# An attention and mixture-of-experts block: the first stage in another order, with its stores, fills and transfers moved between queues

## The chip, the core and the metric

The kernel runs on one core of a Trainium2 chip. The metric is the device time of one execution in microseconds (us). A core has five engines, each with a queue of its own that it works through in order: TensorE (PE in the profile; PEld is its weight load), VectorE (DVE), ScalarE (ACT), GpSimd (POOL) and SyncE (SP). They meet only at semaphores. SyncE, ScalarE and GpSimd can also issue transfers (DMAs), which 16 DMA engines carry out.

## What is computed

The input is 4 batches of 512 tokens with 256 features. The reference, cut to what matters here:

```python
mod = (silu(c) @ wmod).reshape(4, 6, 1, -1)          # sa, ca, ga, sb, cb, gb for each batch
h = layernorm(x) * (1 + ca) + sa
q, k, v = h @ Wq.T, h @ Wk.T, h @ Wv.T               # 32 score maps of width 8, two a head; 16 key maps
probs = softmax(q * D**-0.5 @ k.T + causal_mask)     # for every batch and map, 512 x 512
attn = (probs[:, :, 0] - lam * probs[:, :, 1]) @ v   # two maps of a head, one minus lam times the other
x = x + ga * ((rmsnorm(attn) * g * const) @ Wo.T)    # the size of ga and gb is at least 0.25
h = layernorm(x) * (1 + cb) + sb
x = x + gb * (shared_ffn(h) + top2_of_8_experts(h))
```

## The kernel before

The program has three parts. The first stage prepares: layer norm of each batch (`norm1(b)`, VectorE, with a root on GpSimd), transposes of the tokens (`turn_tokens`), modulation by scale and shift on ScalarE (`modulate1`), and the projections to Q, K and V (`project(b)`). It goes over the 4 batches, two buffers each.

The scores are computed with bf16 products of full accuracy. So Q and K of a batch are split into three bf16 parts each: ScalarE copies part 0 out of PSUM, VectorE takes the rest (`qk_rest`), ScalarE copies part 1, VectorE subtracts it and has part 2 (semaphores `part1`, `rest1`, `part2`, `part3`). SyncE stores the parts of batch `b` to memory (`store(b)`: six transfers of 128 KB for Q, three for K) and loads them back by groups (`load(g, u)`) in a layout in which one product of 72 rows sums all part pairs. There are 32 groups: 8 of each batch, 4 maps in each.

For each group, `row_scores(k, g, ...)` makes the scores with the queries on the partitions, in six steps k = 0 to 5, and VectorE takes the largest of each row (`reduce(k, g)`, six reductions); `split_max` splits these into three bf16 parts, `turn_max` transposes them, ScalarE keeps them (`keep_max`) and SyncE sends them into the last rows of the group's operand (`send_max`, 12 KB). With these rows the scores with the keys on the partitions come out less their maximum (`scores`), so that ScalarE's exponentials need nothing more.

The second part is a loop of 32 turns, one for each group (four to a round, `UNROLL`). Turn g does the scores and exponentials of group g, the products with V of group g-1 (`weigh`), and the row scores and maxima of group g+2; its maxima for group g+1 are sent in the middle of the turn, and the load of group g+3 is issued at its start. Groups 0 and 1 have no turn ahead of them: their row scores are done between the projections and the loop.

The six modulation sections come in two ways. Two (`sa`, `ca`) are made as columns before the first projection. The other four are made as rows (`modulation_rows`) after the last projection; VectorE floors two of them (`signed_floor`), and SyncE writes them to `mod_rows`, broadcasts them to all partitions (`ga_bc`, `sb_bc`, `cb_bc`, `gb_bc`) and writes `gb` to `h2_rows`. These transfers stand in SyncE's queue after `send_max(0, 0, 0)` and ahead of turn 0's `load` and `send_max`.

The third part is the output product, the second norm, the routing and the experts. At its head VectorE does the residual and norm of batch 0 (`residual(0)`) and then reads the heads of the last group (`weighted(31)`, semaphore `heads_read`); TensorE waits for that ahead of `output(1)`.

Besides, SyncE issues the weights of the shared expert (`weights(0)`, five transfers, 1 MB) as the first thing after x, and GpSimd fills `k_x` (four buffers of 75 rows) and `v_all` between the roots of norm 1 and norm 2.

The order of each engine is written out by hand. All functions are closures of one function, `build`; the lines that matter are named in the rows.

Of the kernel before, what the change touches and what calls it, by code (L numbers as in the profile page):

```python
# [43 lines left out]
NSTORE = 3 * NPART  # L44
UNROLL = 4
SEC_SA, SEC_CA, SEC_GA, SEC_SB, SEC_CB, SEC_GB = range(6)
# [19 lines left out]
def build(nc, x, wqkv, wo, gcol, lam4, cT, wmod, wr, wff, sel, out):  # L66
# [12 lines left out]
    with ctx:  # L79
# [91 lines left out]
        aT = [sb(f"aT{i}", [P, KT, T], f32, turning) for i in range(2)]  # L171
        turning.close()
# [32 lines left out]
        max_T = [sb(f"max_T{i}", [NPART * GM, T], bf16, during) for i in range(2)]  # L205
        mx = sb("mx", [P, NB, GM], f32, during)
        mx_rest = sb("mx_rest", [P, NB, GM], f32, during)
        mx_part = sb("mx_part", [P, NB, NPART, GM], bf16, during)
# [40 lines left out]
        stored = [sem(f"stored{b}") for b in range(B)]  # L249
        qk_in = [sem(f"qk_in{u}") for u in range(UNROLL)]  # L250
# [26 lines left out]
        def t_bank(b):  # L277

            return 0 if b % 2 == 0 else 6

# [7 lines left out]
        def pair(k):  # L288
            return 4 + 2 * (k % 2)
# [32 lines left out]
        def _(sp):  # L322
# [18 lines left out]
            weights(0)  # L341

            def store(b):
# [6 lines left out]
                for j in range(NPART):  # L350
                    sp.dma_start(k_parts[b * KVH:(b + 1) * KVH, j].rearrange("g d c t -> g d (c t)"),
                                 qk_part[b % 2][:, 2, j, :]).then_inc(stored[b], 16)
# [23 lines left out]
            sp.dma_start(mod_rows.rearrange("b (s e) -> b s e", e=E), mod_sb[:, :, :]).then_inc(rows_out, 16)  # L376
            sp.wait_ge(rows_out, 16)
            sp.dma_start(ga_bc[:, :, :], mod_rows[:, 0:E].unsqueeze(0).broadcast_to([P, B, E])).then_inc(ga_in, 16)
            sp.dma_start(sb_bc[:, :, :], mod_rows[:, E:2 * E].unsqueeze(0).broadcast_to([P, B, E])).then_inc(sb_in, 16)
# [7 lines left out]
            def turn(n, u, first, last):  # L387
                g = n * UNROLL + u
                if not (last and u + 3 >= UNROLL):
                    if not (first and u == 0):  # L390
                        sp.wait_ge(score_done, 10 * g)
                    load(g + 3, (u + 3) % UNROLL)
# [1137 lines left out]
```

## Time and profile before

| | |
|---|---|
| runs | median 710.51 us of 3 (709.85 to 710.72) |
| profiled execution | 712.41 us, of which the span of the core's instructions is 710.6 us |
| mean granted clock of TensorE | 0.933 of full speed (2.4 GHz; the lower level, 0.50, is 1.2 GHz) |
| TensorE busy | 625.3 us, 88% of the span |
| VectorE busy | 435.6 us, 61% |
| ScalarE busy | 320.5 us, 45% |
| GpSimd busy | 270.7 us, 38% |

Shares are means over parts with different limits. An engine's idle time costs something only where it stands on the chain of work that ends last; so a stretch is read by what ended each wait in it.

### The profile page before, as it was taken

Reading aid. Unit: us, or ns where it says so; the run is one execution under the profiler, and the core shown is the slowest. Engines: PE = TensorE matmul, PEld = TensorE weight load, DVE = VectorE, ACT = ScalarE, POOL = GpSimd, SP = SyncE. Lnnn points to the kernel's source line nnn. Section 1 sums busy time; section 2 is a strip of 40 time slices with the busy share of each in tenths; the row PEclk is TensorE's granted clock in tenths of the full one; section 3 lists DMA queues with packets and bytes.
Section 4 is the critical chain, followed back from the end, with each engine's and each line's share of the span. In section 5 each row is a group of like instructions: output and inputs, shape, how many; then the busy total and the mean of one; then the engine's idle time right before and its main releaser. Section 6 shows DMA issues by size and latency. Waiting matters only on the chain.

```text
span 710.6 us, 11839 instructions
## 1 busy us (share of the span) xinstructions
PE 625.3 (88%) x4125; PEld 386.0 (54%) x4125; DVE 435.6 (61%) x995; ACT 320.5 (45%) x590; POOL 270.7 (38%) x421
## 2 busy tenths in 40 slices
PE   2793767999999999999999876498999999999992
PEld 2451332544545544454454466376777677777772
DVE  5552852889898888888887668637222232223326
ACT  0351033777777777777777511132222232223230
POOL 5200010555555555555555630011334444444422
PEclk9997655999999999999999988599999999999997
DMA  9034281111111111111110069920112222223229
GB/s 299 13 115 160 79 235 43 53 53 51 51 52 45 50 45 50 51 53 52 53 53 2 2 152 269 216 39 9 44 54 94 89 92 89 92 89 104 86 72 303
DMA packets 56410, 63.13 MB, mean 89 GB/s; under 512 B 15316, under 2 KB 47452, under 8 KB 56353
## 3 DMA queue, kind: packets, MB, share of 16 engines
q1 hardware_dynamic: 47840, 43.43, 21.6%
q0 software_dynamic: 4992, 14.47, 6.6%
q10 hardware_dynamic: 3520, 4.49, 1.8%
q8 instruction: 35, 0.57, 0.3%
q14 instruction: 23, 0.18, 0.1%
HBM read 46.73 MB, written 16.15 MB: 88 GB/s over the span
## 4 chain that ended last, share of the span: by engine, by line
PE 71%; DVE 15%; DMA 6%; SPq 4%; issue 2%; ACT 1%; POOL 1%; DVEq 0%; ACTq 0%; POOLq 0%
PE ps L839 48%; PE ps L890 11%; DVE mx L1241 5%; PE ps L1068 2%; PE ps L896 2%; PE ps L1046 2%; DMA k_parts<-qk_part 1%; PE ps L863 1%; DVE xn L1160 1%; DMA gb_bc<-mod_rows 1%; SPq L348 1%; DVE bst L1136 1%; DMA q_x<-max_T 1%; DVE xn L1152 1%; DVE xn L1156 1%
## 5 line engine op out<-in xcount | busy, mean ns | idle before, releaser
L637 ACT ACTIVATE probs<-ps 128x512 f32<-128x512 f32 x320 | 185.8, 595 | 88.4 <-PE ps L839 79.0
L1241 DVE TENSOR_REDUCE mx<-ps 128x4 f32<-128x512 f32 (+2 forms) x192 | 192.1, 1041 | 44.4 <-PE ps L839 44.4
L839 PE MATMUL ps<-q_x,k_x 75*128 75x384 bf16 (+3 forms) x512 | 120.0, 309 | 11.3 <-DMA q_x<-max_T 10.4
L839 PE MATMUL ps<-k_x,q_x 72*128 72x384 bf16 (+3 forms) x512 | 107.2, 313 | 3.4 <-DVE mx L1241 1.2
L839 PE MATMUL ps<-w_all,hT 128*128 x312 | 96.2, 450 | 0.0
L890 PE MATMUL ps<-probs,v_all 128*32 128x512 f32 (+3 forms) x1024 | 90.1, 449 | 0.0
L508 POOL TENSOR_TENSOR o_ss<-o_ss,minus_half 128x8 f32<-128x8 f32 x32 | 52.5, 1641 | 79.8 <-DVE o_ss L1279 79.8
L502 POOL TENSOR_SCALAR_AFFINE_SELECT probs<-probs 128x512 f32<-128x512 f32 x128 | 78.7, 625 | 0.0
L724 ACT ACTIVATE sil<-ps 128x341 f32<-128x341 f32 x55 | 25.1, 457 | 105.3 <-PE ps L839 105.3
L559 POOL DMA_INDIRECT y_rows<-y_sb,to_row x39 | 39.0, 1001 | 82.3 <-DVE y_sb L1448 82.3
L839 PEld LDWEIGHTS ps<-q_x,k_x 75*128 75x128 bf16 x512 | 39.8, 99 | 54.0 <-ACT probs L637 32.5
L839 PEld LDWEIGHTS ps<-w_all,hT 128*128 128x128 f32 x312 | 56.2, 190 | 22.8
L499 POOL TENSOR_TENSOR pace<-minus_half 1x1 f32<-1x1 f32 x96 | 17.6, 183 | 131.1 <-ACT probs L637 131.1
L1448 DVE SCALAR_TENSOR_TENSOR y_sb<-ps,gate,rows 128x256 f32<-128x256 f32 x39 | 18.9, 484 | 78.0 <-PE ps L839 78.0
L839 PEld LDWEIGHTS ps<-k_x,q_x 72*128 72x128 bf16 x512 | 40.9, 101 | 44.5 <-issue 15.9
L1431 DVE TENSOR_TENSOR hh<-ps,sil 128x341 f32<-128x341 f32 x55 | 28.3, 515 | 56.2 <-PE ps L839 56.2
L839 PE MATMUL ps<-mask_ts,ident_b 128*128 128x128 bf16 (+2 forms) x352 | 62.5, 252 | 0.0
L839 PE MATMUL ps<-w_all,hid 114*128 (+1 forms) x234 | 57.1, 380 | 0.0
L730 ACT ACTIVATE hid<-ps 114x384 f32<-114x384 f32 x55 | 27.0, 491 | 62.8 <-PE ps L1068 62.8
L839 PEld LDWEIGHTS ps<-mask_ts,ident_b 128*128 128x128 bf16 x352 | 35.8, 102 | 27.0 <-issue 3.7
L890 PEld LDWEIGHTS ps<-probs,v_all 128*32 128x32 f32 x1024 | 23.8, 109 | 36.9 <-issue 27.3
L839 PEld LDWEIGHTS ps<-w_all,hid 114*128 114x128 f32 (+1 forms) x234 | 41.4, 190 | 4.1
(167 smaller groups left out, 794.0 us busy)
## 6 DMA issues: line engine op xcount, KB each, us to landing
q_x<-q_parts SPq DMA_DIRECT2D x32, 288.0 KB
k_x<-k_parts SPq DMA_DIRECT2D x32, 144.0 KB
y_in<-y_rows SPq DMA_DIRECT2D x8, 512.0 KB, 7.4
w_all<-wff_in SPq DMA_DIRECT2D x13, 256.0 KB
q_parts<-qk_part SPq DMA_DIRECT2D x24, 128.0 KB
w_all<-wff_in SPq DMA_DIRECT2D x8, 336.0 KB
x_sb<-x_in SPq DMA_DIRECT2D x4, 512.0 KB, 7.2
h_rows<-gb_bc SPq DMA_DIRECT2D x4, 512.0 KB, 6.3
```

Source lines behind the costliest of these rows:

```text
L499: pool.tensor_tensor(pace[:, u, stage:stage + 1], minus_half[0:1, 0, 0:1], minus_half[0:1, 0, 0:1], ALU.mult)
L502: pool.affine_select(out=blocks, in_=blocks, compare_op=ALU.is_ge, fill=0.0, base=0, pattern=[[0, GM], [1, P]], channel_multiplier=-1).the ...
L508: pool.tensor_tensor(o_ss[:, :, :], o_ss[:, :, :], minus_half[:, :, 0:2], ALU.pow).then_inc(rooted, 1)
L559: pool.indirect_dma_start(out=y_rows, out_offset=bass.IndirectOffsetOnAxis(to_row[:, j:j + 1], 0), in_=y_sb[i % 3][:, :], in_offset=None, ...
L637: act.activation(probs[par][:, k, :], bank(ring(f"S{k}")), ACT.Exp).then_inc(exp_done, 1)
L724: act.activation(sil[:, :], bank(1, slice(0, HID)), ACT.Silu).then_inc(sil_done, 1)
L730: act.activation(hid[0:HC, :, :], ps[0:HC, 3, 0:NHC * P].rearrange("p (c t) -> p c t", t=P), ACT.Copy).then_inc(hid_done, 1)
L839: return pe.matmul(o, lhsT, rhs, start=start, stop=stop, skip_group_check=True)
L890: last = pe.matmul(ps[32 * c:32 * c + 32, ACC, n * P:T], v_all[:, g, n, :], src, start=n == 0, stop=n == 2, skip_group_check=True)
L1241: return dve.tensor_reduce(mx[:, n, c], src, AX.X, ALU.max).then_inc(max_done, 1)
L1431: dve.tensor_tensor(hh[:, :], bank(2, slice(0, HID)), sil[:, :], ALU.mult).then_inc(hh_done, 1)
L1448: dve.scalar_tensor_tensor(y_sb[i % 3][:, :], bank(4, slice(0, E)), gate[:, 0:1], mine[:, E:2 * E], ALU.mult, ALU.mult).then_inc(y_scaled, 1)
```

## The change

- The row scores of groups 0 and 1 are done inside the projections of batches 2 and 3, at fixed places: after the first half of Q, after Q, after K, and after the first, third and last quarter of V. Both groups use PSUM banks 6 and 7 only, so each step waits for the reduction of the step before it. VectorE's splits and reductions alternate in a fixed order.
- `turn_tokens(b + 1)` goes between K and V of batch b, always into banks 0 and 1; `norm1(b + 2)` goes ahead of the last split of batch b. The buffers of the maxima get other space, free at that time.
- `modulation_rows` and its copy go ahead of the first projection; the floor of the rows goes after the maxima of group 1.
- GpSimd stores the three K parts of each batch; SyncE keeps the six of Q. SyncE's waits for stores of batches 1 to 3 move to the first load that needs them, and ScalarE gets one in turn 1.
- The transfers of the modulation rows go behind the sends of turns 1, 2 and 3, and `weights(0)` behind that of turn 5.
- VectorE does the fills, ahead of its first norm, and only of what is read: 16 of 32 columns of `v_all`, rows 64 to 74 of `k_x`.
- TensorE's wait for the last `heads_read` moves from ahead of `output(1)` into `logits(0)`.

The core of the diff:

```diff
-        def pair(k):
-            return 4 + 2 * (k % 2)
+        def pair(k, g):
+            return 6 if g < 2 else 4 + 2 * (k % 2)
...
-            weights(0)
...
             store(0)
             sp.wait_ge(kones_set, UNROLL)
             sp.wait_ge(stored[0], 16 * NSTORE)
+            sp.wait_ge(stored_k[0], 16 * NPART)
             for g in range(3):
                 load(g, g)
-            for b in range(1, B):
-                store(b)
-            for b in range(1, B):
-                sp.wait_ge(stored[b], 16 * NSTORE)
+            store(1)
+            store(2)
             send_max(0, 0, 0)
-            sp.wait_ge(rows_ready, 1)
...
+            store(3)
...
                 if not (last and u == UNROLL - 1):
                     send_max(g + 1, (u + 1) % UNROLL, (u + 1) % 2)
+                if 1 <= g <= 3:
+                    modulation_out(g - 1)
+                if g == 5:
+                    weights(0)
...
-            for u in range(UNROLL):
-                pool.memset(k_x[u][:, :, :], 1.0).then_inc(kones_set, 1)
-            own.link(pool.memset(v_all[:, :, :, :], 0.0))
-            pool.memset(v_all[:, :, :, VD:VD + 1], 1.0).then_inc(v_set, 1)
+            def store_keys(b):
+                pool.wait_ge(part3, b + 1)
+                for j in range(NPART):
+                    pool.dma_start(k_parts[b * KVH:(b + 1) * KVH, j].rearrange("g d c t -> g d (c t)"),
+                                   qk_part[b % 2][:, 2, j, :]).then_inc(stored_k[b], 16)
+            root(2, var1, rstd1)
+            store_keys(0)
+            root(3, var1, rstd1)
...
             def project(b):
...
+                def rows(k):
+                    g = b - 2
+                    if g < 0:
+                        return
+                    if k == 0:
+                        pe.wait_ge(qk_in[g], 32)
+                        if g == 0:
+                            pe.wait_ge(rows_kept, 1)
+                    if g or k:
+                        pe.wait_ge(max_done, 6 * g + k)
+                    row_scores(k, g, g)
...
+                    if t == 0:
+                        rows(0)
+                        if b == B - 1:
+                            turn_max(0, 0)
                 last.then_inc(q_mm, 1)
+                rows(1)
...
                 last.then_inc(k_mm, 1)
+                rows(2)
+                if b + 1 < B:
+                    turn_tokens(b + 1)
...
+                    if n == 0:
+                        rows(3)
+                    if n == 2:
+                        rows(4)
                 last.then_inc(v_mm, 1)
+                rows(5)
...
+            pe.wait_ge(wmod_rest_in, 16)
+            modulation_rows()
+            pe.wait_ge(mod_ready, 1)
             for b in range(B):
-                if b + 1 < B:
-                    turn_tokens(b + 1)
                 project(b)
...
+                else:
+                    pe.wait_ge(heads_read, GROUPS)
...
-            pe.wait_ge(heads_read, GROUPS)
             for slot in range(1, B + 2):
...
+            dve.memset(v_all[:, :, :, VD + 1:2 * VD], 0.0)
+            own.link(dve.memset(v_all[:, :, :, VD:VD + 1], 1.0))
+            dve.engine_nop().then_inc(v_set, 1)
+            for u in range(UNROLL):
+                dve.memset(k_x[u][HALF:QKMROWS, :, :], 1.0).then_inc(kones_set, 1)
             norm1(0)
...
+            for b in range(B):
+                g = b - 2
+                if b < 2:
+                    split_first(b, 0)
+                    split_first(b, 1)
+                    norm1(b + 2)
+                    split_last(b)
+                    continue
+                reduce(0, g)
+                split_first(b, 0)
+                reduce(1, g)
+                split_first(b, 1)
+                reduce(2, g)
+                split_last(b)
+                for k in range(3, 6):
+                    reduce(k, g)
+                split_max(g, g > 0)
```

## Rows read from the trace of the kernel before

**Rows 1.** Stages (us): busy time and count by engine, clock, DMA share, GB/s.
```profile
89.80:101.10 11.30, 11.16 (x50) 5.82 (x48) 7.75 (x12) 5.69 (x11) 2.12 (x5) 0.50 0.77 228
101.10:111.40 10.30, 0.01 (x1) 0.01 (x1) 1.86 (x5) 0.49 (x1) 0.76 (x2) 0.50 0.71 190
111.40:125.30 13.90, 13.84 (x84) 5.84 (x84) 5.31 (x6) 6.84 (x12) 2.11 (x5) 0.65 0.06 22
125.30:399.70 274.40, 270.29 (x2442) 135.18 (x2442) 238.51 (x497) 206.83 (x361) 147.88 (x271) 1.00 0.15 46
```

**Rows 2.** The chain that ended last, 84 to 126 us: start, length, what.
```profile
88.66 9.20 DMA gb_bc<-mod_rows
...
103.85 7.49 DMA q_x<-max_T
```

**Rows 3.** Timeline, 0 to 48 us: start, length, engine, line, operation, [idle before].
```profile
11.56 3.41 PE L752 MATMUL ps<-sc,wmod_sb 128*128 128x4 f32 x16
...
14.46 8.18 DVE L1160 TENSOR_SCALAR xn<-x_sb,bmv,rstd 128x256 f32<-128x256 f32 x4 [1.13 <-POOL rstd L469]
17.94 3.51 POOL L476 MEMSET v_all<- 128x4096 f32 x1
...
26.18 1.38 DVE L1160 TENSOR_SCALAR xn<-x_sb,bmv,rstd 128x256 f32<-128x256 f32 x4 [1.20 <-POOL rstd L469]
...
34.66 3.60 PE L788 MATMUL ps<-hT,wqkv_sb 128*128 128x512 f32 x8
...
37.77 3.85 SPq L348 DMA_DIRECT2D q_parts<-qk_part  x6
```

**Rows 4.** The chain that ended last, 0 to 60 us.
```profile
43.01 3.00 DMA k_parts<-qk_part
```

**Rows 5.** Timeline, 48 to 90 us.
```profile
69.70 5.39 PE L762 MATMUL ps<-wmod_sb,sc 128*4 128x512 f32 x8 [11.46 <-DVE qk_rest L1204]
...
82.36 0.41 DVE L1127 TENSOR_SCALAR mod_sg<-mod_sb 4x512 f32<-4x512 f32 x1
...
84.68 0.28 DVE L1305 TENSOR_SCALAR mod_sb<-mod_sb 4x256 f32<-4x256 f32 x1
```

**Rows 6.** Costliest groups of instructions: count, busy us, mean ns, idle before.
```profile
L1241 DVE TENSOR_REDUCE mx<-ps 128x4 f32<-128x512 f32 (+2 forms) x192 | 192.1, 1041 | 44.4 <-PE ps L839 44.4
...
L559 POOL DMA_INDIRECT y_rows<-y_sb,to_row x39 | 39.0, 1001 | 82.3 <-DVE y_sb L1448 82.3
```

**Rows 7.** DMA issues of the whole span: queue, count, median us to landing.
```profile
y_rows<-y_sb,to_row POOLq DMA_INDIRECT x39, 2.4
```

**Rows 8.** Timeline of SyncE's queue, 155 to 175 us (a turn's load).
```profile
161.84 0.69 SPq L356 DMA_DIRECT2D q_x<-q_parts  x1
```

**Rows 9.** One microsecond of the same turn; last columns: clock, DMA, GB/s.
```profile
169.00:170.00 1.00, 1.00 (x10) 0.46 (x6) 0.90 (x2) 0.84 (x2) 0.00 (x1) 1.00 0.00 0
```

**Rows 10.** Groups of instructions by shape, 24 to 58 us.
```profile
L1206 DVE TENSOR_TENSOR qk_part<-qk_rest,qk_part 128x1536 bf16<-128x1536 f32 x3 | 5.3, 1758 | 6.5 <-ACT qk_part L620 6.5
L604 ACT ACTIVATE hT<-ps,modc 128x512 f32<-128x512 f32 x7 | 5.1, 771 | 0.2 <-PE ps L776 0.2
L620 ACT ACTIVATE qk_part<-qk_rest 128x1536 bf16<-128x1536 f32 x3 | 4.4, 1478 | 1.6 <-DVE qk_rest L1204 1.6
L1201 DVE SCALAR_TENSOR_TENSOR qk_rest<-ps,qk_part 128x1024 f32<-128x1024 f32 x3 | 3.7, 1223 | 5.6 <-ACT qk_part L612 5.6
```

**Rows 11.** Stretches of 2 us with a change of the granted clock.
```profile
80.00:82.00 2.00, 0.08 (x2) 0.00 (x0) 1.93 (x4) 0.00 (x0) 0.00 (x0) 0.54 0.10 36
...
120.00:122.00 2.00, 2.00 (x24) 0.91 (x16) 0.47 (x1) 0.84 (x2) 0.00 (x0) 0.72 0.04 12
```

**Rows 12.** Timeline, 397 to 446 us.
```profile
411.81 5.12 PE L832 MATMUL ps<-wo_ga,aT 128*128 128x256 f32 x16 [4.11 <-DVE o_w L1262]
...
421.04 5.39 PE L832 MATMUL ps<-wo_ga,aT 128*128 128x256 f32 x16
...
429.04 1.22 DVE L1224 TENSOR_TENSOR x_sb<-ps,x_sb 128x1024 f32<-128x1024 f32 x1
```

More of the change, by code:

```diff
@@ L171, in build @@
         aT = [sb(f"aT{i}", [P, KT, T], f32, turning) for i in range(2)]
+        max_T = [sb(f"max_T{i}", [NPART * GM, T], bf16, turning) for i in range(2)]
+        mx = sb("mx", [P, NB, GM], f32, turning)
+        mx_rest = sb("mx_rest", [P, NB, GM], f32, turning)
+        mx_part = sb("mx_part", [P, NB, NPART, GM], bf16, turning)
         turning.close()
@@ L249, in build @@
         stored = [sem(f"stored{b}") for b in range(B)]
+        stored_k = [sem(f"stored_k{b}") for b in range(B)]
         qk_in = [sem(f"qk_in{u}") for u in range(UNROLL)]
@@ L660, in turn @@
                     act.wait_ge(av_done, 3 * g - 3)
+                if first and u == 1:
+                    for b in (B - 2, B - 1):
+                        act.wait_ge(stored[b], 16 * NSTORE)
+                        act.wait_ge(stored_k[b], 16 * NPART)
                 for k in range(4):
@@ L768, in _, with mm, row_scores, turn_max @@
             pe.wait_ge(consts, 7)
+            def mm(o, lhsT, rhs, start, stop):
+                return pe.matmul(o, lhsT, rhs, start=start, stop=stop, skip_group_check=True)
+            def row_scores(k, g, u):
+                n = 0 if k == 0 else 1 if k == 1 else 2 + (k - 2) // 2
+                maps = range(GM) if k < 2 else range(2 * (k % 2), 2 * (k % 2) + 2)
+                each = (1, 2, 1, 1)[n] if n else 4
+                cols = (n + 1) * P
+                for m, c in enumerate(maps):
+                    o = ps[:, pair(k, g) + m // each, (m % each) * cols:(m % each + 1) * cols]
+                    mm(o, q_x[u][0:QKROWS, c, n * P:(n + 1) * P], k_x[u][0:QKROWS, c // 2, 0:cols],
+                       m % each == 0, False)
+                for h in range(len(maps) // each):
+                    o = ps[:, pair(k, g) + h, 0:each * cols].rearrange("p (m s) -> p m s", m=each)[:, :, n * P:cols]
+                    last = mm(o, ident_b[:, :], mask_ts[:, :].unsqueeze(1).broadcast_to([P, each, P]), False, True)
+                last.then_inc(rowscore_done, 1)
+            def turn_max(g, u):
+                pe.wait_ge(max_parts, g + 1)
+                o = bank(ring("MT")).bitcast(bf16)
+                for n in range(NB):
+                    last = pe.transpose(o[0:NPART * GM, n * P:(n + 1) * P],
+                                        mx_part[:, n, :, :].rearrange("p i c -> p (i c)"), ident_b[:, :])
+                last.then_inc(max_t, 1)
             def turn_tokens(b):
                 pe.wait_ge(xn_ready, NB * b + NB)
-                if b >= 2:
-                    pe.wait_ge(hT_ready, KT * (b - 1))
+                if b:
+                    pe.wait_ge(hT_ready, KT * b)
                 for kt in range(KT):
                     for n in range(NB):
-                        last = pe.transpose(bank(t_bank(b) + kt, slice(n * P, (n + 1) * P)),
+                        last = pe.transpose(bank(kt, slice(n * P, (n + 1) * P)),
                                             xn[b % 2][:, n, kt * P:(kt + 1) * P], ident[:, :])
```

192 lines of the change are left out of this document (78 added, 114 removed).

## The prediction

> **What bounds the kernel now.** I read the table of stages first, then the chain of waits of the first 126 us, then the timeline of that stretch, and last the chain around 400 us. The table [rows 1] shows a long even stretch, 125.3 to 399.7 us, in which TensorE is busy 270 of 274 us at full clock: thirty turns of 9.15 us, none touched by the change. Ahead of it lie 125 us in which little of that kind happens. Turn 0 takes 89.8 to 101.1 at a granted clock of 0.50. Then TensorE does nothing for 10.3 us. Turn 1 takes 111.4 to 125.3, mostly at half clock too. The chain [rows 2] says what it waited for: SyncE had the four broadcasts of the modulation rows to issue (the last landed after 9.20 us) and four writes of h2_rows behind them, and only then the small transfer of the row maxima for turn 1, which needed 7.49 us. So everything is read as one landmark, the end of turn 1, now 125.3; what it moves, the end moves, plus one edit near 400 us.
>
> **Up to the first projection.** The second layer norm's scaling took 8.18 us, the same four operations later 1.38 [rows 3]. Beside the long one lie GpSimd's fills. The Trainium skill, "SBUF — State Buffer", section "SBUF: two separate sides", has VectorE and GpSimd take one port pair by an exclusive lock; by that rule the fills are the cause, and the trace agrees (8.18 against 1.38 us). With the fills gone the modulation columns are ready at 14.46 + 1.38 + 0.4 = 16.2 instead of 22.9. VectorE's fills cover 1,920 + 128 elements of v_all and 4 x 1,024 of k_x per partition: at GpSimd's rate (4,096 in 3.51 us) 5.3 us, against about 4.3 us in which VectorE waits for x. That is 1.0 us late at most and nothing at least; I take nothing.
>
> But TensorE now does the modulation rows before the first projection: after the columns end at 15.0 [rows 3] come 5.39 us [rows 5], so it starts at 20.4 instead of 24.6. Bounds: 3.4 us if all eight run at the pace of the warm projection (eight in 3.60), 6.8 at half that pace. Gain at this point 4.2.
>
> **To the first load.** From the first projection to the end of the split of batch 0 took 13.2 us before. Now the third norm stands ahead of the last step: Q 3.6, copy 1.0 (two thirds of a copy of 1,536 columns, 1.48), split 1.2 and, for half the columns, 0.7, norm about 4.6 (the scaling 1.38; statistics and root 3.2, from the first norm's 5.1 to 8.3 us), last step 1.76 [rows 3, 10]: 12.9, so 33.4 (with the waits between) instead of 37.8. Then SyncE issues six stores in 3.85 and the last lands 3.00 after its issue [rows 3, 4]: 40.3. GpSimd's three go beside them: its DMA instructions take 1.00 each and land 2.4 after issue [rows 6, 7], so about 5.5, hidden under SyncE's 6.85. Before, the loads were issued at 46.1 (43.01 + 3.00, and a little). A load pair issued at 161.8 has landed when the DMA engines fall silent at 169 at the latest [rows 8, 9]; I take 6.7, so group 0 is in SBUF at about 47.
>
> **The new wait.** Projections 0 and 1 are done at 36.3. The first half of Q of batch 2 ends at 38. Then TensorE stands at the row scores of group 0 until 47: 9 us in which the second half of Q, the K and V projections, ScalarE's copies and VectorE's splits all wait, since TensorE runs in order. Before, nothing here waited for a load.
>
> **Projections 2 and 3 with row scores.** From 47 on two banks serve all six steps, so each score waits for the reduction before it, and VectorE takes the six reductions (1.04 each [rows 6]) and three splits in a fixed order. Batch 2: first score 1.0, half of Q 3.4 (at half clock, from 3.60 for both halves), copy 1.0, split 1.2, a reduction 1.0, a score 0.9, the tokens' transposes 1.0, ScalarE's modulation 1.5 (two of 0.77) and copy 1.48, last split 1.76, then reduction, score, reduction, score 4.2 [rows 6, 10]: 18.4 us, and 1.6 for some thirty hand-overs of 0.05, to 67. The scores and transposes, 0.9 to 1.0, are estimates from row scores beside the 1.04 of their reductions. Batch 3 the same with both halves of Q ahead (3.4, and 2.6 between the two clocks) and without the modulation and the tokens' transposes: 18.5 with the maxima's transposes, to 86 with the last reductions' hand-overs. Turn 0 begins at 86 instead of 89.8. That is all that interleaving itself gives. If TensorE were at full clock all through, 4 us less.
>
> **Turns 0 and 1.** Turn 0's scores need the maxima of group 0, sent at 72: landed. Turn 0 took 11.3 at half clock; VectorE now has the last maxima and the five small modulation operations (82.36 to 84.96 before [rows 5]: 2.6 us) just ahead of its reductions, half hidden: 12.7, to 98.7. The maxima for turn 1 are sent at about 92 with only a load ahead of them in SyncE's queue, landed by 96. So the 10.3 us of waiting are gone. Turn 1 took 13.9 after an idle start; between that and 9.15 I take 11.5: its end is at 110.2 instead of 125.3. **Gain 15.1.**
>
> **Later turns.** In turns 1 to 3 the modulation transfers follow the send of each turn; the 9.20 and the h2_rows writes then lie ahead of the next send, as before 7.49 us lay ahead of one. That send has some 4.5 us to spare in a turn, so 0 to 3 us are lost; I take 1. The shared expert's weights, five issues at the 0.64 us of a store [rows 3], 3.2 us, stand in turn 5 behind its send and ahead of the next load; SyncE's own three issues of a turn, at 0.7 to 0.8 each, leave it over 6 us, so they are hidden. If an issue took twice as long they would still fit. Nobody reads these weights before the last stage. ScalarE's new wait in turn 1 is for stores that landed near 89: nothing.
>
> **Near 400 us.** The wait for the heads' read is moved from ahead of the output product of batch 1 to the first logits. That product ran at 411.8 for 5.12 us after a wait of 4.11; now it can start at 407.7 and end at 412.8, and VectorE turns to residual 1 at 413.1 instead of 417.0. Behind it the next product still starts at 421.0, for it waits for GpSimd's scaled weights and ScalarE's copy, and takes 5.39, to 426.4 [rows 12]; residual 2, at 429.0 before, follows it at 426.5. That leaves 2.5 of the 3.9 us.
>
> **Sum.** 15.1 - 1 + 2.5 = 16.6. The profiled execution took 712.4 for a span of 710.6, the runs a median of 710.5: 694 for a run.
>
> **A rule that speaks against it.** Storing keys from GpSimd costs nothing above. The Trainium skill, "SBUF — State Buffer", the box on the trap in which VectorE blocks DMA, says that descriptors of a GpSimd DMA can't be written while VectorE holds the shared pair. By that the three stores would stretch over the norm beside them. No row before has such a store beside VectorE work of this kind.
>
> **Rivals.**
> - *The clock stays up.* The granted clock was full in the projections, fell when TensorE then stood idle, rose again, and fell at 80 us, when row scores with waits between them ended; it came back within 120 to 122, in turn 1 [rows 11]. The first speaks for a fall during the new wait, the second for another in the interleaved part, and so against this rival. If neither: batches 2 and 3 lose 4 us, turn 0 takes about 9.5, turn 1 9.5: end of turn 1 at 101, time 685.
> - *The clock comes back late.* Turn 1 runs as before at 13.9, and the sends wait 3 us: 699; with the two batches wholly at half clock (5 more), 704. For it: turn 0 was busy 11.16 of 11.30 us and did not raise it [rows 1].
> - *GpSimd's stores land late.* Each us beyond 1.4 moves the load, the new wait and all behind it one for one. At 5 us late (each descriptor run waiting for a VectorE operation of 1 to 1.8 us), 698 to 699; at 15 the change would do nothing in effect.
> - *Slower: the turns run on at half clock.* Without the 10 us pause the clock may stay low beyond turn 1. TensorE's 9.0 us of work a turn (270 over thirty) would be 18: 9 us per turn. From the second such turn the gain is gone; three give 721. Against it: the attention products of turn 1 did raise it before.
>
> **How the numbers follow.** Forecast 0.50; clock up 0.15; clock late 0.16; stores late 0.09; slower 0.07; gains that cancel 0.03. A measurement of this kernel tells about 0.2% (1.4 us) from no change. Faster by more 0.90, within 0.03, slower 0.07. The likeliest case alone spans 689 to 699 (the bounds 3.4 to 6.8 on the modulation rows, 0 to 1 on the fills, 0 to 3 on the sends, 9.15 to 13.9 on turn 1). The range takes in clock up, clock late and late stores: 683 to 706.
>
> **What would show it.** Right: the second scaling at 1.4 us; first projection at 20 to 21; loads issued at 40; TensorE idle about 38 to 47 before the first row scores, and a fall of the clock there; turn 0 at 84 to 88; no pause of over 2 us before turn 1; end of turn 1 at 108 to 113; the output product of batch 1 ahead of the read of the last heads. Wrong: a load that lands before 43 or after 51, a clock of 1.00 through 50 to 100 us, a 0.50 beyond 120, or a pause of several us ahead of turns 2 to 5 or 7, where the moved transfers lie.

## The result, and the profile after

The changed kernel took 704.24 us (median of five runs, 701.95 to 706.18) against 709.85 (709.57 to 710.72) for the kernel before, run beside it: a ratio of 0.9912, interval 0.9892 to 0.9933. It is faster, by 5.6 us where 16.6 were forecast. The profiled execution is the slowest of the five, 706.18 for a span of 704.4.

The table of stages of the changed kernel answers to [rows 1]. Its columns are those of [rows 1]; the five stretches are turn 0, turn 1, turns 2 and 3, turn 4, and turn 5.

```profile
88.70:100.50 11.80, 11.39 (x50) 5.76 (x48) 10.19 (x16) 5.71 (x11) 2.24 (x5) 0.50 0.26 89
100.50:113.40 12.90, 12.83 (x84) 5.56 (x83) 7.09 (x11) 7.17 (x13) 2.88 (x7) 0.69 0.12 38
113.40:131.80 18.40, 18.27 (x167) 9.18 (x165) 16.34 (x35) 13.76 (x25) 9.80 (x18) 1.00 0.56 165
131.80:146.70 14.90, 12.59 (x85) 5.67 (x84) 8.50 (x18) 7.09 (x13) 4.92 (x9) 0.77 0.57 172
146.70:156.00 9.30, 9.24 (x85) 4.62 (x83) 8.27 (x18) 6.98 (x13) 4.88 (x9) 1.00 0.51 145
```

The 10.3 us without work ahead of turn 1 are gone, and turn 1 ends at 113.4 and not at 125.3: 11.9 us gained. Then turn 4 takes 14.9 us where 9.25 is the pace of its neighbours. TensorE is idle for 2.3 us in it, and the granted clock is 0.77 in the mean: 5.6 us are given back. Six of its microseconds ran wholly at the lower clock:

```profile
136.00:142.00 6.00, 6.00 (x35) 2.46 (x34) 1.92 (x2) 2.72 (x5) 2.21 (x4) 0.50 0.60 149
```

The chain of waits (start, us, what) of the changed kernel says for what:

```profile
126.08 0.59 ACT max_T L617
126.70 7.41 DMA q_x<-max_T
134.11 0.05 issue
134.16 0.39 PE ps L784
```

It is a wait as in [rows 2] again, 7.49 us there, three turns later: the small transfer of the maxima was sent while large ones were still moving. SyncE's queue (start, us to issue) says which. Before, these were the four writes of h2_rows (h_rows in the profile; 512 KB each), which wait for the last broadcast, and a load behind them:

```profile
97.87 3.37 SPq L384 DMA_DIRECT2D h_rows<-gb_bc  x4
```

In the changed kernel they are the four broadcasts, 512 KB each, issued in turn 2. The last of them landed at 130.43, when SyncE could issue the writes, 3.7 us before the maxima landed:

```profile
118.25 0.43 SPq L376 DMA_DIRECT2D ga_bc<-mod_rows  x1
...
119.81 1.50 SPq L376 DMA_DIRECT2D gb_bc<-mod_rows  x1
...
130.43 3.39 SPq L381 DMA_DIRECT2D h_rows<-gb_bc  x4
```

What is left of the lead, 6.3 us at the end of turn 5, is nearly the whole difference of the spans (6.2).

The timeline of VectorE and TensorE in the first 24 us of the changed kernel (start, us, engine, line, operation) answers to [rows 3]:

```profile
1.26 1.66 DVE L1199 MEMSET v_all<- 128x1920 f32 x1 [1.26 <-PEq L1572]
...
3.47 0.91 DVE L1203 MEMSET k_x<- 11x1024 bf16 x1 [0.32 <-DVE v_all L1200]
...
6.69 0.91 DVE L1203 MEMSET k_x<- 11x1024 bf16 x1 [0.16 <-issue]
...
7.63 1.41 DVE L1168 BATCH_NORM_STATS2 bst<-x_sb 128x6 f32<-128x256 f32 x4
...
16.97 1.38 DVE L1192 TENSOR_SCALAR xn<-x_sb,bmv,rstd 128x256 f32<-128x256 f32 x4 [1.13 <-POOL rstd L473]
...
17.43 6.45 PE L775 MATMUL ps<-wmod_sb,sc 128*4 128x512 f32 x8
...
23.81 3.70 PE L842 MATMUL ps<-hT,wqkv_sb 128*128 128x512 f32 x8
```

The scaling of the second norm fell from 8.18 to 1.38, as forecast. But the fills end only at 7.60, the norm behind them starts 2.5 us later than before, and the modulation rows take 6.45. The first projection starts at 23.8, 0.8 us earlier than before and not 4.2. In the chain, load 0 is issued at 43.76, its keys land 7.83 after their issue, and the first row scores start:

```profile
40.06 3.64 DMA q_parts<-qk_part
43.69 0.02 SPq L360
43.72 0.05 issue
43.76 0.88 SPq L348
44.65 0.05 issue
44.70 7.83 DMA k_x<-k_parts
52.52 0.05 issue
52.57 1.03 PE ps L784 x5
```

### The profile page after: what moved, and what is told of

It is laid out like the page before. It is cut to its first block, busy times and chain, and to the rows that moved or that the text cites. A ratio compares the mean times of both kernels' runs of the same rounds, so it can differ in the third digit from the quotient of the medians.

```text
span 704.4 us, 11844 instructions
## 1 busy us (share of the span) xinstructions
PE 626.6 (89%) x4125; PEld 385.5 (55%) x4125; DVE 434.9 (62%) x1001; ACT 320.3 (45%) x590; POOL 271.1 (38%) x427
## 4 chain that ended last, share of the span: by engine, by line
PE 73%; DVE 12%; SPq 6%; DMA 4%; issue 2%; ACT 2%; POOL 1%; DVEq 0%; POOLq 0%; ACTq 0%
PE ps L784 50%; PE ps L929 11%; DVE mx L1262 5%; SPq L329 3%; PE ps L1101 2%; SPq L336 2%; PE ps L935 2%; PE ps L1079 2%; PE ps L842 2%; PE ps L806 1%; DMA k_x<-k_parts 1%; DMA q_x<-max_T 1%; PE ps L775 1%; DVE qk_part L1248 1%; DMA rows<-h_rows 1%
## 5 line engine op out<-in xcount | busy, mean ns | idle before, releaser
L784 PE MATMUL ps<-k_x,q_x 72*128 72x384 bf16 (+3 forms) x512 | 107.2, 313 | 22.6 <-DMA k_x<-k_parts 11.1
L516 POOL TENSOR_TENSOR o_ss<-o_ss,minus_half 128x8 f32<-128x8 f32 x32 | 52.5, 1642 | 79.8 <-DVE o_ss L1334 79.8
L1480 DVE TENSOR_TENSOR hh<-ps,sil 128x341 f32<-128x341 f32 x55 | 28.3, 515 | 60.6 <-PE ps L784 60.6
L507 POOL TENSOR_TENSOR pace<-minus_half 1x1 f32<-1x1 f32 x96 | 17.7, 184 | 78.6 <-ACT probs L657 78.6
```

The source lines that it names most:

```text
L516: pool.tensor_tensor(o_ss[:, :, :], o_ss[:, :, :], minus_half[:, :, 0:2], ALU.pow).then_inc(rooted, 1)
L784: return pe.matmul(o, lhsT, rhs, start=start, stop=stop, skip_group_check=True)
L1480: dve.tensor_tensor(hh[:, :], bank(2, slice(0, HID)), sil[:, :], ALU.mult).then_inc(hh_done, 1)
```

## Experiments

Theory after the result: the transfers of the modulation rows were moved, not removed, and hold up turn 4 in place of turn 1; the fills and the modulation rows keep the first projection late; and the edit near 400 us gave nothing. The rivals were that the maxima are late for another reason, that the lead is lost to the clock whatever the order, and that the parts of the first stage are worth what was forecast. All medians below stand beside runs of the kernel before on the same chip (708.9 to 711.1 us there), and ratios are to those. The expectations' 704.2 is the changed kernel's own median. Where two kernels are compared in us, their profiles are meant, or the text says medians. In this section and the last a turn starts with its first exponential, and it ends with the start of its last transpose of the heads, 0.3 us ahead of the bounds in the tables.

**The transfers spread over turns 1 to 9** (the changed kernel otherwise).
```
-    if 1 <= g <= 3: modulation_out(g - 1)
+    if 1 <= g <= 9: modulation_out(g - 1)  # rows; 4 broadcasts, one a turn; 4 writes, one a turn
-    if g == 5: weights(0)
+    if g == 10: weights(0)
```


> The changed kernel, with its modulation transfers spread further: the rows go out in turn 1 as before, then one broadcast in each of turns 2 to 5, one write of h2_rows in each of turns 6 to 9, and the shared expert's weights in turn 10. Theory A (the bytes of four broadcasts, issued together in turn 2, stand in SyncE's queue ahead of the next maxima): the chain shows no DMA wait of 7.41 us ahead of turn 4, TensorE is not idle there for 2.26 us, its granted clock stays at 1.00 through turns 4 and 5, and the end of turn 5 comes 4 to 5 us earlier (155.9 becomes about 151); the whole is 698.5 to 700.5 us against the changed kernel's 704.2. Theory B (the maxima are late for another reason, such as the load ahead of them or SyncE's own wait): the idle time stays and the time is within 1 us of 704.2. Theory C (the gap goes, but the end is set by SyncE's weight transfers of the tail in absolute time): turn 5 ends earlier and the whole stays within 1 us of 704.2.

696.59 us (694.68 to 697.13), ratio 0.9805 (0.9765 to 0.9845). Theory A, with a time below its range. Turns 2 and 3, and 4 and 5, of this kernel (columns as in [rows 1]):

```profile
109.30:127.80 18.50, 18.37 (x167) 9.25 (x166) 16.44 (x35) 13.86 (x25) 9.83 (x18) 1.00 0.35 104
127.80:146.30 18.50, 18.37 (x167) 9.25 (x166) 16.45 (x35) 13.86 (x25) 9.78 (x18) 1.00 0.36 109
```

No idle time, full clock, 9.25 us a turn. Of the 9.7 us that turn 5 ended earlier in the two profiles, 5.6 are this. The other 4.1 lay at the end of turn 1 already, where the two kernels still issue the same work. So of the 7.6 us by medians, 5.6 are seen in turn 4, and the rest is not traced.

**The fills behind the copy of the modulation columns** (the changed kernel otherwise).
```
-dve.memset(v_all ...); 4 x dve.memset(k_x ...); norm1(0)
+norm1(0) ... dve.engine_nop().then_inc(mod_ready, 1); dve.memset(v_all ...); 4 x dve.memset(k_x ...)
```


> The changed kernel, with VectorE's fills of v_all and k_x moved from ahead of the first norm to behind the copy of the modulation columns. Theory A (the fills stand on the path to the first projection): the first norm starts at about 1.3 us and not 7.6, the columns and the first projection come 2 to 3 us earlier, load 0 too, and the whole is 701 to 702.5 us against 704.2. Theory B (the norm is bounded by the arrival of x, not by the fills): the first projection moves by less than 1 us and the time stays within 1 us. Theory C (the lead is lost again ahead of turn 0, since the wait for load 0 is set by other things): the first projection is earlier, turn 0 starts within 1 us of 88.7.

699.95 us (697.0 to 703.32), ratio 0.9843 (0.9801 to 0.9885). Theory A: the first norm starts at 5.02 (not at 1.3, for it waits for x), the first projection at 19.9, the first row score at 48.8, and turn 1 ends at 106.7, not 113.1. But the maxima were then waited for ahead of turn 4 (6.11 us) and again ahead of turn 5 (7.69), and 8.2 us went there.

**The modulation rows between projections 1 and 2** (the changed kernel otherwise).
```
-modulation_rows(); for b in range(B): project(b)
+for b in range(B):
+    if b == 2: modulation_rows()
+    project(b)
```


> The changed kernel, with the four matmuls of the modulation rows (6.45 us on TensorE) moved from ahead of the first projection to between the second and the third, where TensorE was idle for 11 us until load 0 landed; ScalarE copies them there. Theory A (they lie on the path to the first projection): the first projection starts 4 to 6 us earlier, the split of batch 0 and load 0 as much, the idle time before the row scores falls from 11 to about 5 us, turn 0 starts 4 to 6 us earlier, and the whole is 698.5 to 700.5 us against 704.2. Theory B (the first projection waits for VectorE's copy of the columns and ScalarE's modulation of batch 0 nearly as long): the first projection gains under 2 us and the whole under 2 us.

703.45 us (698.83 to 706.23), ratio 0.9906 (0.9872 to 0.9939): by the time theory B, by the trace neither. The first projection starts 3.5 us earlier, at 20.3, but its eight matmuls take 5.20 us, not 3.7. The first row score comes 2.8 us earlier, the end of turn 1 4.5. Ahead of turn 4 the maxima take 8.49 us, and 7.5 us go there.

**The transfers ahead of turn 0 again** (the changed kernel otherwise).
```
+for step in range(3): modulation_out(step)
 for u in range(UNROLL): turn(0, u, True, False)
...
-    if 1 <= g <= 3: modulation_out(g - 1)
```


> The changed kernel, with one part undone: the modulation's rows, its four broadcasts and the four writes of h2_rows are issued at one stretch ahead of turn 0, as in the kernel before (the shared expert's weights stay in turn 5). Theory A (2 MB of broadcasts delay whatever maxima stand behind them, wherever they are put): the wait of about 7.5 us for the maxima comes back ahead of turn 1, with a slow clock behind it, and the one ahead of turn 4 goes; the whole is 1 to 4 us slower than the changed kernel, 705 to 708. Theory B (the move of the transfers was worth the whole pause that it removed, 7.5 us and more): 711 to 715 us, no faster than the kernel before. Theory C (no net worth): within 0.7 us of 704.2.

720.6 us (717.81 to 722.33), ratio 1.0153 (1.0111 to 1.0196): worse than either theory, and slower than the kernel before. Its chain has both transfers of [rows 2], with the next load's two issues between, each 1.2 us:

```profile
96.30 10.69 DMA gb_bc<-mod_rows
...
110.41 1.24 SPq L348
111.66 0.04 issue
111.70 1.23 SPq L350
112.93 0.04 issue
112.98 7.59 DMA q_x<-max_T
```

Turn 1 ends at 131.4. The kernel before issued its four broadcasts from 86.72 on, over 3 us ahead of turn 0; here the rows are ready later, and they go out from 94.78 on, 6 us into it.

**The same spreading in the kernel before**, with nothing else of the change.
```
-4 broadcasts and 4 writes of h2_rows ahead of turn 0
+in turns 2 to 9, one each: if 2 <= g <= 9: modulation_out(g - 1)
```


> The kernel before, with one edit: its modulation rows still go out ahead of turn 0, but the four broadcasts go one in each of turns 2 to 5 and the four writes of h2_rows one in each of turns 6 to 9. Nothing else of the change is in it. Theory A (the pause of the transfers ahead of turn 1 and the slow clock behind it are most of what the first stage can give back): turn 1 ends at 113 to 116 us and not at 125, no later turn is held up, and the whole is 698 to 701 us, so that the other parts of the change are worth 2 to 4 us together (the changed kernel with the same spreading took 696.6). Theory B (the new order of the projections and row scores is worth what the prediction gave it, 3 us at turn 0, and the fills and stores more): 702 us or more.

696.34 us (696.14 to 697.24), ratio 0.9810 (0.9769 to 0.9850). Theory A, and more so: this one edit gives what the whole change and the spreading give together. Turn 0 and turn 1:

```profile
89.00:100.20 11.20, 11.20 (x49) 5.74 (x46) 7.64 (x12) 5.82 (x11) 2.12 (x5) 0.50 0.03 11
100.20:110.90 10.70, 10.63 (x84) 4.90 (x83) 7.06 (x11) 7.05 (x13) 2.88 (x7) 0.85 0.15 45
```

Turn 1 ends at 110.6 where it ended at 125.0.

**The edit near 400 us alone**, in the kernel before.
```
-pe.wait_ge(heads_read, GROUPS)          # ahead of the output projections
 def logits(b):
+    if not b: pe.wait_ge(heads_read, GROUPS)
```


> The kernel before, with one edit: TensorE's wait for VectorE's last reading of the heads moves from ahead of the output projections to ahead of the first router logits. Theory A (as predicted, this is worth 2.5 us, for the chain of residuals ends earlier): 706 to 707.5 us. Theory B (the end of this stage is set by SyncE, which issues the weights of the eight experts until it can send the first shared rows): output(1) runs 4 us earlier, the shared rows are issued within 1 us of where they were, and the whole stays within 1 us of the kernel before.

710.59 us (707.98 to 713.01), ratio 1.0017 (0.9992 to 1.0041): no gain, and the reason is neither of the two. The chain:

```profile
418.82 3.58 PE ps L1019 x16
422.40 6.44 PE ps L832 x16
428.87 1.24 DVE x_sb L1225
```

Output product 2 now follows the first logits and takes 6.44 us, so residual 2 starts at 428.9, as before (429.04 in [rows 12]). With product 1 done early, TensorE stood idle for 6.3 us ahead of these logits; the granted clock behind it was 0.50 in the logits, which took 3.58 and not 1.95, and 0.56 in product 2, against 0.68 before. The first rows were sent at 455.55, before at 455.71.

**Row scores behind all projections**, then **the same on two pairs of banks** (both on the changed kernel with spread transfers).
```
-rows(0) ... rows(5) between the products of project(2), project(3)
+for g in range(2): for k in range(6): row_scores(k, g, g)     # after project(3)
```
```
-return 6 if g < 2 else 4 + 2 * (k % 2)      # pair(k, g)
+return 4 + 2 * (k % 2)      # and a score waits for the reduction of the last but one
```


> The changed kernel with the modulation transfers spread (696.6 us), and with the row scores of groups 0 and 1 taken out from between the projections of batches 2 and 3: they follow all four projections, as in the kernel before. Theory A (interleaving gives nothing, for TensorE then waits 11 us for load 0 in the third projection, and the row scores that were to fill gaps run in that order anyway): turn 0 starts within 1.5 us of where it did, the whole is 695 to 698.5 us. Theory B (interleaving saves the 3 us or more that the prediction gave it): 699.5 us or more. Theory C (it costs, since the load's wait holds up the projections too): 694 us or less.

> The kernel of the run before it (the changed kernel, transfers spread, row scores behind all projections, 706.2 us), with one edit: the row scores of groups 0 and 1 again change between two pairs of banks, as in the kernel before, where the changed kernel gives them one pair, since the projections hold the other. Theory A (it was the single pair that cost: with it every row score waits for the reduction of the one before, 28.4 us for twelve against 15.5 us with two pairs): the twelve take 15 to 17 us, turn 0 starts at 84 to 86 us and not at 97, the whole is 691 to 696 us, as fast as the interleaved order or faster. Theory B (the order itself cost the 10 us): 702 us or more.

706.21 us (702.5 to 709.91), ratio 0.9943 (0.9904 to 0.9983) on one pair; 693.92 (692.9 to 697.22), 0.9771 (0.9712 to 0.9830) on two. The first run alone would have said that interleaving saves 10 us. The second shows that it was the pair. The stretch of the twelve row scores, first on one pair, then on two:

```profile
68.60:97.10 28.50, 15.08 (x60) 6.51 (x61) 13.70 (x17) 0.63 (x2) 1.77 (x3) 0.50 0.20 58
```
```profile
68.10:85.20 17.10, 13.90 (x60) 7.06 (x61) 13.43 (x17) 0.60 (x2) 1.77 (x3) 0.50 0.32 92
```

TensorE's 14 to 15 us and VectorE's 13.5 run one behind the other on one pair, beside each other on two. Against the fair form the interleaving gains nothing: 696.59 with it, 693.92 without, intervals that overlap.

**The keys' stores on SyncE again** (the changed kernel with spread transfers).
```
+for j in range(NPART): sp.dma_start(k_parts[...], qk_part[b % 2][:, 2, j, :])   # in store(b)
-pool.dma_start(k_parts[...], ...)
```


> The changed kernel with the modulation transfers spread (696.6 us), with one part undone: the three stores of k of each batch are issued by SyncE behind its six of q, as in the kernel before, and not by GpSimd. Theory A (a second queue saves the issue of three stores, 0.60 to 0.67 us each, ahead of load 0, and as much in each later batch): load 0 is issued about 2 us later, turn 0 starts 1 to 3 us later, the whole is 698 to 700 us. Theory B (the issue is hidden, since the stores of q are as long in landing): within 1 us of 696.6.

697.93 us (695.79 to 698.74), ratio 0.9802 (0.9747 to 0.9857) against 0.9805: not told apart. The profile's turn 0 starts 2.5 us later than with GpSimd's stores, but no later than in the changed kernel itself (89.3), and 1.3 of the 2.5 stand in the modulation rows, ahead of the stores (6.24 and 4.98). The second queue is worth at most about a microsecond or two.

**Spread transfers, late fills and late rows together.**
```
+ the edits of the first three experiments
```


> Three edits of the changed kernel together: the modulation transfers spread over turns 1 to 9, VectorE's fills behind the copy of the modulation columns, and the matmuls of the modulation rows between the second and the third projection. Alone they gave 7.6, 4.3 and 0.8 us; the last two lost most of their lead again in the wait ahead of turn 4, which the first takes away. Theory A (each lead at the end of turn 1, 6.4 and 4.5 us in the profiles, is kept once that wait is gone): turn 1 ends at 100 to 104 us, the whole is 688 to 692 us. Theory B (the leads of the fills and of the rows are one and the same, since load 0 or the slow clock sets the end of turn 1): turn 1 ends at 106 to 109 us, the whole is 694 to 697 us.

695.47 us (693.76 to 696.16), ratio 0.9787 (0.9746 to 0.9828): theory B. The first projection starts 4.7 us earlier than with spreading alone (17.7 and 22.4), but takes 5.93 us and not 3.63; the split of batch 0 is 2.5 us earlier, and load 0 takes 8.19 us to land, not 6.82. The first row score is left with 0.8 us.

**The last split ahead of the norm, with interleaved and with separate row scores.**
```
-norm1(b + 2); split_last(b)
+split_last(b); norm1(b + 2)          # batches 0 and 1; GpSimd: store_keys(b) ahead of root(b + 2)
```
```
 store(0)
+store(1)                              # only with separate row scores
 ... for g in range(3): load(g, g)
-store(1)
```


> Five edits of the changed kernel, with its interleaved row scores kept: the modulation transfers spread, the fills behind the columns, the modulation rows between the second and the third projection (these three together took 695.5 us), and the last step of the split of batches 0 and 1 ahead of the first norm of batches 2 and 3, with GpSimd's stores of k ahead of its roots in the same way. Theory A (load 0 is late because the split of batch 0 stands behind a norm on VectorE): the split ends at 27.5 to 29 us and not at 31.1, load 0 lands 2 to 4 us earlier than 49.3, turn 0 starts 2 to 3 us earlier than 85.5, the whole is 692 to 694 us. Theory B (the landing is set by the queue and the loads behind it): the split is earlier, load 0 lands within 1 us of 49.3, the whole is 694.5 to 697 us.

> The same five edits, but with the row scores behind all projections on two pairs of banks, and with the stores of batch 1 issued ahead of the first three loads (they stood behind them, and the projection of batch 3 waited 9.3 us for them to land). Theory A (what sets turn 0 is the order of SyncE's queue: with the stores first, the projections end at 55 to 60 us and the row scores, 15.5 us for twelve, start at once, the loads having landed): turn 0 starts at 72 to 77 us, 8 to 12 us ahead of the interleaved order, the whole is 683 to 689 us. Theory B (the loads then come as late as the projections end, and the row scores wait for them): turn 0 starts at 80 to 85 us, 690 to 696 us.

690.07 us (688.79 to 695.71), ratio 0.9728 (0.9661 to 0.9794), theory A and more than it said: the last step of the split starts at 28.3 (31.2 without the edit), the first row score at 45.6, turn 0 at 80.3, 5.2 us earlier where 2 to 3 were expected. And 683.98 us (682.15 to 689.89), ratio 0.9634 (0.9561 to 0.9707), theory A at its end: turn 0 at 77.1. The second is faster than both given kernels, by 27 us of median against the kernel before.

**What was still open: queue or bytes, and what set turn 0.** In the first of three runs the changed kernel's four broadcasts stay in turn 2, from GpSimd's queue; the others take one edit of the fastest kernel back.
```
+if u == 2: pool.wait_ge(rows_out, 16); 4 x pool.dma_start(rows_bc, mod_rows...)   # was sp.dma_start
```
```
-store(1)  ahead of the first three loads    (second run)
+store(1)  behind them
```
```
-if b == 2: modulation_rows()                 (third run)
+modulation_rows()  ahead of project(0)
```


> The changed kernel, with its four broadcasts issued together in the third turn as they were, but from GpSimd's queue, and the four writes of h2_rows in turn 8 on SyncE's (the rows still go out in turn 1). The bytes and the moment are nearly those of the changed kernel; what differs is that no transfer of SyncE stands behind them in one queue. Theory A (the order within SyncE's queue held up the maxima, 7.41 us): no wait for maxima of over 2 us ahead of turns 4 and 5, the clock stays at 1.00, the whole is 696 to 699 us, as with the spread transfers. Theory B (the 2 MB fill the DMA engines themselves, from whichever queue): the maxima of turn 4 or 5 still take 6 us or more, turns 3 to 5 lose 3 us or more between them, the whole is 701 to 705 us.

> The fastest kernel so far (684.0 us), with one edit undone: the stores of batch 1 are again issued behind the first three loads, as in both given kernels. Theory A (the order of SyncE's queue is what let the projections run through): the projection of batch 3 waits 5 us or more for the stores of batch 1, turn 0 starts 4 to 8 us later than 77.1, the whole is 688 to 692 us. Theory B (earlier splits alone let the stores land in time, so that two pairs of banks behind all projections are the whole gain): within 1.5 us of 684.0.

> The fastest kernel so far (684.0 us), with one edit undone: the matmuls of the modulation rows stand ahead of the first projection, as in the changed kernel. There they took 4.98 to 6.45 us, but the first projection's eight matmuls then took 3.63 us where they took 5.2 to 5.9 without them; between the projections the rows took 3.53 us. Theory A (the place is worth what it moves the first projection by, less those 2 us, and TensorE has no idle time in the middle to hide them): turn 0 starts 0 to 2 us later than 77.1, the whole is 683.5 to 686 us. Theory B (the first projection's start sets all behind it): turn 0 starts 4 us or more later, 688 us or more.

From GpSimd: 702.3 us (701.59 to 703.57), ratio 0.9903 (0.9874 to 0.9931), no different from the changed kernel's 0.9912. The chain and, for the stretch that holds the wait, the engines:

```profile
125.98 0.60 ACT max_T L617
126.59 6.77 DMA q_x<-max_T
133.80 0.99 PE ps L929 x8
```
```profile
131.00:140.00 9.00, 7.38 (x72) 3.53 (x70) 6.76 (x16) 5.16 (x10) 4.20 (x8) 1.00 0.60 196
```

Nothing but a load stood ahead of the maxima in SyncE's queue, and they still took 6.77 us. So broadcasts from another queue are enough to hold them up, as theory B has it. The Trainium skill, "DMA: Bandwidth & Descriptors", section "Issuing engines are not separate DMA queues", has transfers from all issuing engines run on the same 16 DMA engines and interleave. The trace agrees, with its 6.77 us. What SyncE's order adds at the same moment is not shown, since GpSimd issued the broadcasts 5 us later than SyncE had, just ahead of the maxima:

```profile
123.55 0.89 POOL L525 DMA_DIRECT2D ga_bc<-mod_rows  x1
...
125.95 0.76 POOL L525 DMA_DIRECT2D gb_bc<-mod_rows  x1
...
175.40 3.41 SPq L376 DMA_DIRECT2D h_rows<-gb_bc  x4
```

The loss was less than theory B said, 1.8 us and not 5.6: TensorE was idle 1.6 us, not 2.3, and its clock did not fall. The time lies in theory B's range all the same, since turn 1 had ended at 113.0, 4 us later than with the spread transfers, which the edit did not cause. The last row shows the other half: the four writes, 2 MB too, issued together on SyncE's queue in turn 8, landed within 6.6 us of their issue, about when the next maxima went out (183.85), and the turn whose maxima were sent behind them took 9.37 us and not 9.25. The broadcasts in this run took up to 11.5 us to land. In these runs, then, it is not the bytes alone that count, but whether they are still on their way when the small transfer is sent.

With the stores of batch 1 behind the loads: 688.73 us (687.1 to 688.86), ratio 0.9700 (0.9672 to 0.9728), in theory A's range, though the interval overlaps with that of the fastest kernel (not with that of the run below), and not by its reason: ahead of the copies of batch 3 the chain has a gap of only 2.1 us, put down to nothing, and turn 0 starts 2.8 us later, of which 0.8 come from the first projection (6.68 us against 5.88), ahead of the edit. Turn 1 ends 5.4 us later, with a granted clock of 0.69 over turn 1 against 0.89. So the time speaks for the order of these stores, but the trace shows at most 2.1 us of it. With the modulation rows first: 683.56 us (682.55 to 688.56), ratio 0.9637 (0.9611 to 0.9663): no difference, turn 0 at 76.0.

## Why the prediction was right or wrong

- **What bounds, and the pause** [rows 1, 2]: right. The pause ahead of turn 1 went, and turns 0 and 1 took 11.8 and 12.9 us where 12.7 and 11.5 were forecast. Spreading alone in the kernel before gave as much as the whole change and the spreading together, so the rest of the first stage gave nothing that the medians show (696.59 and 696.34).
- **Later turns: wrong, and the main step that failed.** "That send has some 4.5 us to spare in a turn, so 0 to 3 us are lost; I take 1." It lost 5.6 us in the profile, 7.5 and 8.2 in two others, and in medians the spreading gave 7.6 us back. The wait was priced nearly right, 7.41 us against the 7.49 of [rows 2], and the 2.3 us for which TensorE stood idle lie within the bounds. The term put at nothing is what came behind: the granted clock fell to 0.50 from 136 to 142 us, and over 3 us more were lost. And the step moved the pause where it could have removed it: the four broadcasts came along to turn 2 in one piece. The prediction's last line names this place, "a pause of several us ahead of turns 2 to 5", as what would make it wrong; two more of its signs were seen, the clock of 0.50 beyond 120 and a load that landed after 51 (at 52.5).
- **Fills: wrong.** 0 to 1.0 us late were the bounds, 2.5 was found. The size was nearly right (5.3 us forecast, 5.5 of fills and 0.9 of gaps); they started at 1.26, and the four parts of k_x cost 0.91 each and 0.16 between them.
- **Modulation rows**: 6.45 us, within 3.4 to 6.8, not the 5.39 of the sum. By the chains, four profiles of kernels alike up to this point show 4.98 to 6.38.
- **First load: missed by a size.** From its first issue 6.7 us were forecast, 7.83 of landing behind 0.94 of issue found; 11.1 us of idle TensorE, not 9, with the clock falling inside it, as forecast. The two batches took 36.1 us, not 39, so turn 0 stood at 88.7, not 86. These three points are 3.2 us of the forecast at the end of turn 1 (110.2 and 113.4).
- **GpSimd's stores**: right, and its rival, late stores, did not come. They are issued from 37.08 on, three in 2.08 us, and the chain waits for SyncE's store of q, not for them. The norm's scaling, at 41.77, came after their issue had ended (39.16). By the Trainium skill's box on the trap in which VectorE blocks DMA ("SBUF — State Buffer", section "SBUF: two separate sides"), the descriptors of a GpSimd DMA cannot be written while VectorE holds the port pair that the two share. No run here shows that effect.
- **Near 400 us: wrong.** Output product 1 did start early (401.20, 3.62 us), but "the next product still starts at 421.0 ... takes 5.39" failed: alone in the kernel before, it started at 422.40 and took 6.44, behind an idle time of 6.3 us and at a lower clock, and the 2.5 us were gone. In the changed kernel, with the chain about a microsecond shorter, SyncE had issued the experts' weights until 448.93 and sent the first rows at 449.04; these took 4.99 us to land and not 2.38. Before, 3.1 us had passed between the last weights and the first rows; that the weights were still moving is the likely reason.

Forecast less found, by the profiles: 3.2 at turn 1, 4.6 later turns, 2.5 near 400 us, in sum 10.3 of the 10.4 us that the spans miss (16.6 forecast, 6.2 found). That the last term fits so well is partly luck: the first rows landed only 4.1 us earlier than before (454.0 and 458.1), and 2.1 us came back in what follows, which no run here explains. It is luck, too, that 704 stands among the rivals, for a late clock with both batches at half clock: the batches took 36.1 us, less than the 39 forecast, and turn 1 12.9, not 13.9.

Two of the prediction's sums do not come out, without bearing on this: a late clock and sends that wait 3 us, of which 1 is in the sum already, give 698 and not 699; the bounds of the likeliest case give 689 to 701, not 699.

## What to carry over

A transfer that holds up another is not cured by a later place if it stays in one piece: four broadcasts in one turn, with the four writes next, cost 5.6 to 8.2 us, from GpSimd and without the writes 1.8, and 512 KB a turn nothing. The four writes alone, as many bytes, but landed about when the next small transfer was sent, cost 0.1. Price a moved stall with the time until it has landed and with the clock that may fall behind it, and try the smallest edit alone first: here the spreading by itself gave as much as the whole rewritten stage with it. When an order is undone for comparison, its buffers go with it: here one pair of banks in place of two cost 12 us, and that looked like a gain of the order.

## What was not expected of the hardware

The first 512-column matmuls ran at half pace, whether they were the modulation rows or the first projection, while the profile's granted clock reads 1.00. TensorE had been at transposes and narrow matmuls since 12.35 us. Of the changed kernel's first 512-column matmuls, which are the modulation rows, and of its first projection behind them, the weight loads show the spacing:

```profile
19.09 0.13 PEld L775 LDWEIGHTS ps<-wmod_sb,sc 128*4 128x4 f32 x1 [0.72 <-issue]
19.94 0.13 PEld L775 LDWEIGHTS ps<-wmod_sb,sc 128*4 128x4 f32 x1 [0.72 <-issue]
...
24.35 0.19 PEld L842 LDWEIGHTS ps<-hT,wqkv_sb 128*128 128x128 f32 x1 [0.24 <-issue]
24.78 0.19 PEld L842 LDWEIGHTS ps<-hT,wqkv_sb 128*128 128x128 f32 x1 [0.24 <-issue]
```
```profile
17.43:23.88 6.45, 6.45 (x10) 0.94 (x9) 1.17 (x5) 1.45 (x2) 0.00 (x0) 1.00 0.00 0
```

One matmul takes 0.85 us at first and 0.43 later. In the fastest kernel the first projection comes first and takes 5.88 us, and the modulation rows, in the middle, 3.53. So what stands first pays some 2 us for what follows (1.5 to 3 in these profiles), and moving the rows out of the way is worth only the rest. The Trainium skill, "TensorE: Matmul & The Clock Gate", Part 1 on the clock gate, has half the clock as the default, which activity releases; the pace here agrees, the recorded 1.00 does not.

The same code also differs from run to run ahead of turn 0. In four profiles of kernels that are alike up to there, turn 0's first exponential came at 86.9, 88.4, 89.3 and 89.3 us, and in the three that are alike to the end of turn 1 it ended at 109.0, 113.0 and 113.1: a few microseconds of this stage can't be told by one profile.
